# An order of groups, replications further ahead, and one block without low halves on VectorE in a two-layer feature-crossing kernel

### What is the reference?

```python
z0 = jnp.einsum('bid,bjd->bdij', x0, x0).reshape(B, D, F0 * F0)
cur0 = jax.nn.relu(jnp.einsum('bdk,kl->bld', z0, W0))        # F0 = 39, L = 128
next_h, direct0 = jnp.split(cur0, 2, axis=1)
z1 = jnp.einsum('bid,bjd->bdij', x0, next_h).reshape(B, D, F0 * Fk)   # Fk = 64
cur1 = jax.nn.relu(jnp.einsum('bdk,kl->bld', z1, W1))
z = jnp.sum(jnp.concatenate([direct0, cur1], axis=1), axis=-1)
h = jnp.concatenate([z, dense_ctx], axis=1)
h = jnp.maximum(h @ W_top1 + b_top1, 0.0)
h = jnp.maximum(h @ W_top2 + b_top2, 0.0)
y = h @ W_top3
```

### Which lines change?

The second block's first layer-0 group stands one place earlier, ahead of layer 1 of the first block. Replications of groups 5 to 12 are placed two groups ahead, before the third tile of group n-2; those of groups 2 to 4 and 13 to 15 are placed by hand. Groups 16 and 17, layer 1 of the third block, have no split: all four tiles are weighed in fp32. Of the counts of products that the third quarter's gathers wait for, seven of ten are lower by one.

```diff
 GROUPS = (
-    (0, 0, 0), (0, 0, 1), (1, 0, 0), (0, 1, 0), (0, 1, 1), (1, 0, 1), (1, 0, 2), (1, 0, 3), (1, 0, 4),
+    (0, 0, 0), (0, 0, 1), (0, 1, 0), (1, 0, 0), (0, 1, 1), (1, 0, 1), (1, 0, 2), (1, 0, 3), (1, 0, 4),
     (1, 1, 0), (1, 1, 1), (1, 1, 2), (0, 2, 0), (0, 2, 1), (1, 1, 3), (1, 1, 4),
...
     if layer == 0 or b < 2:
         return []
-    by = "v" if g < 20 else "p"
-    first = 3 if by == "v" else 2
+    if g < 20:
+        return []
     if part == PAIRS - 1:
-        return [(first, 3, by)] * (first < 3) + [(3, 4, "f")]
-    return [(first, 4, by)]
+        return [(2, 3, "p"), (3, 4, "f")]
+    return [(2, 4, "p")]
...
 FIRST_REPS = 2
-REP_AT = {(0, 1): 2}
-for n in range(3, N):
-    REP_AT[(n - 1, 0) if n < 14 else (12, 2) if n == 14 else (n - 2, 1)] = n
+REP_AT = {(2, 0): 2, (2, 1): 3, (3, 1): 4, (12, 1): 13, (12, 3): 14, (13, 2): 15}
+for n in (*range(5, 13), *range(16, N)):
+    REP_AT[(n - 2, 1 if n > 15 else 2)] = n
...
-    (10, 11, 12, 13, 14, 14, 15, 16, 17, 18),
+    (10, 11, 11, 12, 13, 14, 14, 15, 16, 17),
```

### What does the profiler show before the change?

One profiled execution on the slowest core, in us unless ns is written; L12 is line 12 of the kernel. 1 busy time (PEld: TensorE's weight loads), 2 busy tenths in 40 slices (PEclk: granted clock), 3 DMA queues, 4 the chain that ended last, 5 costly groups with the idle time before them and its releaser, 6 DMA issues.

```text
span 156.4 us, 1425 instructions; the slowest of 8 cores (152.4 to 156.4 us)
## 1 busy us (share of the span) xinstructions
PE 131.0 (84%) x539; PEld 73.1 (47%) x539; DVE 91.8 (59%) x108; ACT 34.5 (22%) x61; POOL 67.6 (43%) x57
## 2 busy tenths in 40 slices
PE   0081699599997799777999996989999997999985
PEld 0021367476774533433543452445335445657564
DVE  0006360548979773796655899867666975650240
ACT  3000000902001000503002452230227241244031
POOL 0677430264542575325546670660068253652100
PEclk9999999999999999996999999999999999999996
DMA  3793649000000000000000000000000000000000
GB/s 34 200 250 58 225 116 233 11 5 4 8 4 2 4 7 6 6 4 4 4 2 5 2 0 0 0 4 0 0 0 0 0 0 0 0 4 2 0 2 0
DMA packets 3999, 4.72 MB, mean 30 GB/s; under 512 B 1614, under 2 KB 2526, under 8 KB 3992
## 3 DMA queue, kind: packets, MB, share of 16 engines
q1 hardware_dynamic: 2712, 4.30, 10.2%
q0 software_dynamic: 1280, 0.33, 3.1%
HBM read 4.63 MB, written 0.00 MB: 30 GB/s over the span
## 4 chain that ended last, share of the span: by engine, by line
PE 39%; DVE 11%; issue 2%; ACT 2%; DVEq 0%
PE acc L556 22%; DVE z L389 7%; PE acc L574 2%; PE acc L572 2%; PE acc L573 2%; PE rep L513 2%; PE rep L498 2%; PE acc L629 1%; PE acc L593 1%; DVE parts L368 1%; DVE top_cur L443 1%; PE rep L623 1%; PE acc L587 1%; DVE top_dir L408 1%; ACT z_high L294 1%
## 5 line engine op out<-in xcount | busy, mean ns | idle before, releaser
L556 PE MATMUL acc<-z,w_sb 128*128 128x256 f32 (+4 forms) x214 | 84.4, 522 | 0.0
L389 DVE TENSOR_TENSOR z<-rep,hidden 128x1024 f32<-128x1024 f32 x40 | 47.4, 1216 | 26.8 <-PE rep L513 13.6
L260 POOL DMA_INDIRECT gathered<-table,rows_at x40 | 39.6, 991 | 45.2 <-DVE z L389 31.6
L556 PEld LDWEIGHTS acc<-z,w_sb 128*128 128x128 f32 (+2 forms) x214 | 40.1, 201 | 20.6 <-issue 14.1
L277 POOL TENSOR_TENSOR z_low<-z,z_high 128x1024 fp32r<-128x1024 f32 (+1 forms) x13 | 27.8, 2138 | 32.1 <-ACT z_high L294 32.0
L294 ACT ACTIVATE z_high<-z 128x1024 fp32r<-128x1024 f32 (+1 forms) x18 | 15.2, 863 | 46.5 <-DVE z L389 46.5
L389 DVE TENSOR_TENSOR z<-rep,x_copies 117x1024 f32<-117x1024 f32 (+2 forms) x16 | 16.9, 1087 | 13.0 <-PE rep L498 4.3
L572 PE MATMUL acc<-z_high,w_high 128*128 128x512 f32 x25 | 15.8, 634 | 0.0
L605 PE MATMUL rep<-sel_half_sb 128*128 128x512 bf16 x8 | 3.6, 631 | 7.7 <-DMA sel_half_sb<-sel_half 7.7
L574 PE MATMUL acc<-z_low,w_high 128*128 128x512 f32 x25 | 9.8, 394 | 0.0
L573 PE MATMUL acc<-z_high,w_low 128*128 128x512 f32 x25 | 9.8, 392 | 0.0
(11 more groups left out here) (60 smaller groups left out, 80.4 us busy)
## 6 DMA issues: line engine op xcount, KB each, us to landing
w_sb<-w SPq DMA_DIRECT2D x5, 256.0 KB
gathered<-table,rows_at POOLq DMA_INDIRECT x40
sel_half_sb<-sel_half SPq DMA_DIRECT2D x1, 512.0 KB, 6.0
wt_sb<-wt SPq DMA_DIRECT2D x1, 512.0 KB
w_sb<-w_a SPq DMA_DIRECT2D x1, 409.5 KB
w_t<-w_b SPq DMA_DIRECT2D x1, 409.5 KB
sel_sb<-sel SPq DMA_DIRECT2D x1, 256.0 KB
wt_cur<-wt SPq DMA_DIRECT2D x1, 256.0 KB
```

The source lines that it names most:

```text
L260: pool.indirect_dma_start(out=gathered[:, q, turn, :], out_offset=None, in_=table, in_offset=bass.IndirectOffsetOnAxis(ap=rows_at[:, q, tu ...
L389: nc.vector.tensor_tensor(z[0:rows, g % NZ, a:e, 0:width], rep[0:rows, a:e, 0:width], over_tiles(other, e - a), ALU.mult).then_inc(prod_do ...
L556: last = nc.tensor.matmul(out, w, z[0:k, slot, j, 0:width], start=(part == 0 and j == whole[0]), stop=(final and not split and j == whole[ ...
```

### How fast was the old version?

| | |
|---|---|
| median of 3 runs | 159.09 us (158.73 to 159.16) |
| profiled execution, its own time | 158.2 us |
| its span, slowest core | 156.4 us (cores 152.4 to 156.4) |
| PE busy | 131.0 us, 84% |
| DVE busy | 91.8 us, 59% |
| POOL busy | 67.6 us, 43% |
| ACT busy | 34.5 us, 22% |
| PE, 50 to 55 us | 3.41 us of 5, granted clock 1.00 |
| PE, 65 to 70 us | 3.35 us of 5, granted clock 1.00 |
| PE, 70 to 75 us | 3.63 us of 5, granted clock 0.66 |

### What did the forecast say?

Up to about 76 us TensorE was taken to run in order, stopping only where a replication waits for VectorE's product. The terms -0.3 -0.7 +0.34 = -0.66 us gave 158.4 us, range 157.2 to 159.6.

### Did it help?

New time over old: 0.9879, so faster.

The changed kernel takes 157.01 us (156.64 to 157.52, 4 runs) against 158.91 us (158.43 to 159.16, 4 runs). The ratio is 0.9879, 95% interval 0.9857 to 0.9901: 1.9 us or 1.2% faster. Medians and ranges hold every execution, while ratios leave out those that count as slow (over 1.5% above the fastest of their kernel, or one die over 1% behind the other at a lower clock), here the one of 157.52 us. The time is that of the slowest core, and there the two profiles differ oddly.

What follows compares the result with a forecast made beforehand.

Steps and rivals of the forecast that it cites:

- The first block pair: Second block's layer 0 fills the time hidden is formed, but replications and one product stand before it: even, 0.2 us either way.
- Replicating two ahead: Earlier replication saves perhaps 0.3 us from 36 to 48 us; then the third block's layer-0 groups end about 0.7 us sooner.
- The 2.02 us stay: Wait of group 18's replication, set by layer 0, hidden, two products and a split in a row: untouched, so unchanged.
- The fp32 tiles cost 2 x 0.17 us: Two tiles as whole fp32 matmuls, 0.86 us each instead of three of 0.23 us: 0.34 us more on TensorE.
- Behind 76 us nothing changes: After about 76 us, where the change no longer acts, no gain or loss was expected.
- The way to the other side: Replication 12 idles TensorE 1.4 us or more near 49 us and it comes back slowly: 160.0 us; chance of slower 0.21.

### Why was the prediction wrong: the clock of the slowest core, not the work?

The forecast was 158.4 us, 0.7 us below the 159.09 us known then; measured were 157.01 us, 1.9 us below the kernel before. The direction was right and the cause was missed.

**The main cause.** The new order of groups took a stop of TensorE out of group 0, and TensorE came to its full clock up to 3 us sooner: with that stop alone put back, the changed kernel took 158.25 instead of 157.01 us, so this one stop is worth 1.2 of the 1.9 us (1.5 us by the ratios to the kernel before on each chip). In these traces TensorE went through the first groups at 1.2 GHz, rose to 2.4 GHz between 20 and 28 us, and fell back for some microseconds behind some later stops. The kernel before had three stops that matter: (A) at 21 us, inside group 0, 0.2 us of wait and 0.33 us of small replication matmuls; (B) 1.8 to 2.0 us at 25 to 29 us, waiting for hidden and the product behind it; (C) 2.02 us near 70 us, behind two products and a split. On its cores the granted clock stayed at 0.50 until as late as 27.5 us, or fell back to 0.50 from 29 to 33 us, or fell at 70 to 75 us; one core of eight was spared and took 152.4 us where the slowest took 156.4 us. The change took A away and cut B to 1.32 us. The clock then rose by 24.5 us on every core and did not fall at 30 us; only C remained, on one core of the traced execution. Runs that closed these stops one at a time or together (filled: eight matmuls whose result is overwritten run in the stop), with what they took in us:

| | A | B | C | time | ratio to the kernel before |
|---|---|---|---|---|---|
| kernel before | open | open | open | 158.6 to 158.9 | 1 |
| before, replication of group 2 moved out of group 0 | closed | open | open | 155.18 to 158.62 | none |
| before, C filled | open | open | filled | 158.30 | 0.9978 |
| changed kernel, A put back | open | cut | open | 158.25 | 0.9976 |
| changed kernel | closed | cut | open | 157.01 | 0.9879 |
| changed kernel, low halves put back | closed | cut | open | 155.76 | 0.9794 |
| before, order of groups alone changed | closed | cut | open, but no fall there in the trace | 154.91 | 0.9759 |
| before, all three | closed | filled | filled | 154.93 | 0.9776 |
| changed kernel, C filled | closed | cut | filled | 154.58 | 0.9751 |

Closing C alone, or cutting B with A open, gives 0.3 to 0.4 us against the kernel before on the same chip, and neither is clear of the noise. Closing A alone left the time anywhere between 155.18 and 158.62 us, by execution. All three give 3.7 us in the old order. The time is that of the slowest of eight cores, and one open stop can be enough to slow one of them.

The Trainium skill, "TensorE: Matmul & The Clock Gate", Part 1, section "What's actually happening", says that the slow clock is the default which activity lifts, and that the window in which activity is watched is free-running and isn't reset when a kernel starts. The traces agree: in one execution of the kernel before the rise came at 22.3 us on core 1 and at 27.5 us on core 4, whose copies of the first block had begun at 14.6 and 14.7 us.

**The steps of the forecast, one by one.**

- *The first block pair, put at even, 0.2 us either way.* This is the step that failed. The forecast listed the waits of TensorE as 1.88, 0.91, 0.81 and 2.02 us and priced each by its length. The stop of 0.2 us at 21 us was not among them and stood in the sum at nothing. Its removal let the fourteen records of groups 0 and 1 run on and brought the clock up about 3 us sooner: on core 3 at 24.5 instead of 27.5 us, and the copies of the second block at 25.2 instead of 27.0 us. Putting that stop back into the changed kernel moved them to 26.9 us and the time to 158.25 us.
- *Replicating two ahead, put at 0.3 us up to 48 us and 0.7 us behind it.* Over-sized. The two waits went from 0.92 and 0.81 us to 0.52 us and nothing, but new ones came (0.62 us at 32 us). From the copies of the second block to those of the fourth, core 3 took 41.88 us before (26.98 to 68.86) and 41.63 us after (25.22 to 66.85): 0.25 us, although a replication of 0.3 us moved into that stretch. With the order alone changed, and no replication two ahead, the kernel took 154.91 us, and the whole change with its last stop filled took 154.58 us: together with the fp32 tiles and the new counts of the gathers they add 0.3 us, on two chips and not clear of the noise.
- *The 2.02 us stay.* Right: 2.01 us after. That the stop costs more than its length was in the rows that the forecast rested on (four replication matmuls in 1.70 us instead of 1.04 us, at a granted clock of 0.66 from 70 to 75 us), and was used only as a risk elsewhere. Filling it in the changed kernel gave 2.4 us (2.0 us by the ratios).
- *The fp32 tiles cost 2 x 0.17 us.* Right in size where the clock is up: 4.30 against 4.14 us around the first of them. With the low halves put back, however, the changed kernel took 155.76 us, 1.25 us less. In the traced executions of both, core 3 is the slowest with the same fall near 69 us, and its span differs by 0.9 us: 0.2 us ahead of that stop, 0.4 us over the two tiles and 0.3 us where the clock falls once more in the last layers. The rest of the 1.25 us is which cores the falls reach in which execution, down to 153.91 us with no span over 152.1 us; that the tiles decide this is not shown.
- *Behind 76 us nothing changes.* Right on core 3 up to the last layers: the copies of the fifth block came at 98.6 instead of 100.5 us and the last layers at 147.3 instead of 149.2 us, both 1.9 us sooner. But there the clock fell at 150.8 us, in the middle of a dense layer whose matmuls then took 2.79 us; before, they were done in 1.95 us when it fell at 153.8 us. The core ended only 1.0 us sooner.
- *The way to the other side*, 1.4 us of idling near 49 us: the wait there was 0.52 us and the clock held.

**What the work itself is worth.** With the clock up on all cores until the last layers, the old order took 154.93 us and the changed kernel 154.58 us. The 0.35 us between them, taken on two chips and not clear of the noise, answer to the 0.66 us that the forecast summed. By subtraction, the other 1.5 us or so of the 1.9 are the clock.

**What stays open.** With the order alone the clock fell on no core of the traced execution, although the stop of 2.03 us near 70 us was there; one of its other executions took 157.08 us, with one core at 155.3 us. With the rest of the change it fell on core 3 of the traced one, and in the other executions two or three cores show the same mean clock of 0.94 and spans of 154.6 to 155.7 us. Which of two equal stops costs the clock differs from core to core and from execution to execution, and no run here tells by what rule. The new counts for the gathers were not tried alone.

### What carries over to other kernels?

Read the granted clock of every core, not only of the slowest, before summing instruction times, and check it against the length of equal matmuls, since a core whose clock record begins late shows too high a mean (0.98 on the slowest core of the kernel before): where cores that do the same work differ by 3 us, the price of a stop is not its length but the matmuls that run at half clock behind it. When the time is that of the slowest core, closing one of several such stops may show next to nothing, and the same one 2 us once the others are closed (the stop near 70 us: 0.4 us alone, 2.0 to 2.4 us in the changed kernel), so close them together before judging any. A stop that can't be removed can be filled with matmuls into a free bank: here eight of them took those 2.0 to 2.4 us off the time.

### What did the hardware show that was not expected?

- A stop of 0.2 us of wait and 0.33 us of small matmuls, while the clock was still at 0.50, put the rise off: 24.5 us at the latest without it, up to 27.0 us with it in the same kernel.
- Stops of 1.96 to 2.03 us cost the clock on some cores and not on others of the same execution. The stop of 1.32 us, which took the place of the second, cost it on none of the 40 cores in five traced kernels. The price at 70 us in the kernel before: from the replication of group 18 to that of group 19 4.14 us on core 1 (68.65 to 72.79) and 5.84 us on core 3 (71.27 to 77.11), 1.7 us.
- A core that rose late could fall again behind the next stop: at 27.1 us up, at 30.5 us down, and the eight records behind it took 3.53 instead of 1.89 us.
- The clock also falls in the last layers, between 147 and 154 us on every core, and when it does is worth up to 1.65 us: the sixteen records of line 629 took 1.95 us on core 3 of before, where it fell at 153.8 us, and 3.60 us on core 2, where it fell at 148.7 us.
